# Query loops of the L0_gnn gate: four product buffers, each sum two iterations after its products and between two products, no fold in the last iteration

## The edit

The work of an iteration goes to one of four product buffers: the two of `gate_work`, and two in the ring slot that held the first gate matrix (`Wgh`), which is used up before the loop. That slot goes back to the ring with the last unit (`Wqi`) instead of `Wgh`. The sum of iteration it - 2 now stands between the two products of iteration it. A product no longer waits for the sum that read its buffer. The last iteration has no fold on GpSimd; VectorE sums its 64 queries directly, ahead of the sum of iteration 46, which is now the last.

```diff
@@ -730,6 +730,8 @@
             load(q, ("Wgh", l), dram["L0_gnn_Wg"][0])
             load(q, ("Wqh", l), dram["L0_gnn_Wq"][0])
             load(q, ("Wqi", l), dram["L0_gnn_Wq"][1])
+            at_wgh = [key for slot, key in q.turns].index(("Wgh", l))
+            q.turns.append((q.turns.pop(at_wgh)[0], ("Wqi", l)))
             if l == 0:
                 query_rows_sp(q)
             for name, c, blocks in NODE_ROWS:
@@ -746,6 +748,8 @@
 
         def step_bank(l, step):
             return hidden_bank(l, step % 3 - 1) if step % 3 else 4
+
+        LAST_QI = QB * DC - 2
 
         def gate_bank(o):
             return (6, 7, 4)[o // 2]
@@ -810,7 +814,7 @@
             for f in range(DC - 1):
                 for o in (4, 5):
                     query_product(o, f)
-            pe.wait_ge(*at("qi", (l, QB * DC - 1)))
+            pe.wait_ge(*at("qi", (l, LAST_QI)))
             for o in range(DC):
                 t = query_product(o, DC - 1)
                 if o % 2:
@@ -841,7 +845,7 @@
                       bias=bcol[:, 2, o:o + 1]).then_inc(*mark("alpha", (l, o)))
 
         def tanh_act(a, l, f):
-            a.wait_ge(*at("qi", (l, QB * f + QB - 1)))
+            a.wait_ge(*at("qi", (l, QB * f + QB - 1 if f < DC - 1 else LAST_QI)))
             a.act(gth[:, f, :], qiT[:, f, :], ACT.Tanh).then_inc(*mark("tanh_qi", (l, f)))
 
         def gate_dve(v, l):
@@ -865,7 +869,7 @@
             v.wait_ge(*at("split_lo", (l, TC - 1, 1)))
             for it in range(QB * DC):
                 f, b = divmod(it, QB)
-                w = work[:, it % 2, :]
+                w = gate_products(l, it)
                 for q in range(2):
                     step = 2 * it + q
                     bank = step_bank(l, step)
@@ -873,12 +877,13 @@
                     s4 = PS[:, bank:bank + 2, :].rearrange("p a (n l) -> p (a n) l", l=QL)
                     q4 = bc(qT[:, f, b * QL:(b + 1) * QL].unsqueeze(1), [P, QN // 2, QL])
                     w4 = w[:, q * 1024:(q + 1) * 1024].rearrange("p (n l) -> p n l", l=QL)
-                    if it >= 2:
-                        v.wait_ge(*at("qi", (l, it - 2)))
+                    if it == 2:
+                        v.wait_ge(*at("unit_free", ("Wgh", l)))
                     v.tt(w4, s4, q4, ALU.mult).then_inc(*mark("weighed", (l, step)))
-                if it:
-                    qi_dve(v, l, it - 1)
+                    if q == 0 and it >= 2:
+                        qi_dve(v, l, it - 2)
             qi_dve(v, l, QB * DC - 1)
+            qi_dve(v, l, LAST_QI)
             v.wait_ge(*at("tanh_qi", (l, DC - 2)))
             v.tt(gth[:, 0:5, :], gth[:, 0:5, :], hT[:, 0:5, :], ALU.subtract)
             v.wait_ge(*at("tanh_qi", (l, DC - 1)))
@@ -889,16 +894,30 @@
                 v.then(v.tt(gth[:, o2, :], gth[:, o2, :], galpha[:, o2, :], ALU.mult))
                 v.tt(hT[:, o2, :], hT[:, o2, :], gth[:, o2, :], ALU.add).then_inc(*mark("gated", (l, g)))
 
+
+        def gate_products(l, it):
+            if it % 4 < 2:
+                return work[:, it % 4, :]
+            return unit(("Wgh", l))[:, (it % 4 - 2) * QN * QL:(it % 4 - 1) * QN * QL]
+
         def qi_dve(v, l, it):
             f, b = divmod(it, QB)
-            w = work[:, it % 2, :].rearrange("p (n l) -> p n l", l=QL)
-            v.wait_ge(*at("folded", (l, it)))
-            v.red(qiT[:, f, b * QN:(b + 1) * QN], w[:, :, 0:QL // 4 if it % 2 else QL // 2],
-                  ALU.add).then_inc(*mark("qi", (l, it)))
+            w = gate_products(l, it).rearrange("p (n l) -> p n l", l=QL)
+            if it == QB * DC - 1:
+                v.wait_ge(*at("weighed", (l, 2 * it + 1)))
+                n = QL
+            else:
+                v.wait_ge(*at("folded", (l, it)))
+                n = QL // 4 if it % 2 else QL // 2
+            v.red(qiT[:, f, b * QN:(b + 1) * QN], w[:, :, 0:n], ALU.add).then_inc(*mark("qi", (l, it)))
 
         def gate_pool(g, l):
-            for it in range(QB * DC):
-                w = work[:, it % 2, :].rearrange("p (n l) -> p n l", l=QL)
+            for it in range(QB * DC - 1):
+                w = gate_products(l, it).rearrange("p (n l) -> p n l", l=QL)
                 g.wait_ge(*at("weighed", (l, 2 * it + 1)))
                 n = QL // 2
                 t = g.tt(w[:, :, 0:n], w[:, :, 0:n], w[:, :, n:2 * n], ALU.add)
```

## The program it belongs to

```python
def _gate(h, q, Wg, bg, Wq, bq):
    B, L, F = q.shape
    N = h.shape[0] // B
    h3 = h.reshape(B, N, F)
    hg = jnp.einsum('bnf,gf->bng', h3, Wg[:, :F])
    qg = jnp.einsum('blf,gf->blg', q, Wg[:, F:]) + bg
    attn = jax.nn.sigmoid(hg[:, :, None, :] + qg[:, None, :, :])
    qi = jnp.einsum('bnlf,blf->bnf', attn, q)
    alpha = jax.nn.sigmoid(jnp.einsum('bnf,gf->bng', h3, Wq[:, :F]) + jnp.einsum('bnf,gf->bng', qi, Wq[:, F:]) + bq)
    hn = alpha * jnp.tanh(qi) + (1.0 - alpha) * h3
    return hn.reshape(B * N, F)
```

## The kernel as it stood

| What | Value |
| --- | --- |
| Median of the timed runs | 1969.66 us (1969.59 to 1973.7) |
| The profiled execution: time, span of its trace | 1972.03 us, 1969.9 us |
| 250 to 290 us (first query loop): PE, DVE, ACT, POOL busy | 36.77, 37.37, 23.50, 34.76 of 40 us |
| Granted TensorE clock from 174.9 to 622 us, in both loops | 1.00 (of 2.4 GHz) |
| Busy share of the span: PE, DVE, ACT, POOL | 94%, 36%, 22%, 15% |
| One step on TensorE (six products), one sigmoid of 1024 columns | 1.47 us, 1.01 us |
| One product beside an iteration on TensorE, start to next start | 0.44 us |
| Folds of two iterations on GpSimd, one behind the other | 6.0 us |
| First and last start of a product on VectorE | 174.9 us, 610.5 us |

### One profiled run, no edit

How to read it: one execution, slowest core, us unless ns; L and a number is a source line. 1 busy time by engine, 2 the same in 40 slices (tenths; PEclk the granted TensorE clock), 3 DMA queues, 4 the chain that set the end, 5 groups by cost and what they waited for, 6 DMA issues and landing times.

```text
span 1969.9 us, 25563 instructions
## 1 busy us (share of the span) xinstructions
PE 1843.6 (94%) x11292; PEld 1083.5 (55%) x11292; DVE 704.3 (36%) x1257; ACT 439.1 (22%) x778; POOL 299.1 (15%) x173
## 2 busy tenths in 40 slices
PE   7999998999999999989999998888899999999999
PEld 4665444674446655668765433333456554766666
DVE  4315998109997221145231000001322242133320
ACT  0114555116553111033221000000521010131110
POOL 0003888007884000000000000000000000000000
PEclk9999999999999999987999999999999999999999
DMA  9215000404002677720347999999635236112750
GB/s 371 97 24 174 19 1 6 186 9 160 1 1 98 234 296 300 301 105 17 124 165 273 424 429 428 428 428 428 287 121 221 98 124 273 72 73 75 280 224 17
DMA packets 33792, 364.18 MB, mean 185 GB/s; under 512 B 6797, under 2 KB 10133, under 8 KB 11690
## 3 DMA queue, kind: packets, MB, share of 16 engines
q1 hardware_dynamic: 29568, 358.35, 45.5%
q10 hardware_dynamic: 4106, 4.10, 0.7%
HBM read 356.93 MB, written 0.79 MB: 182 GB/s over the span
## 4 chain that ended last, share of the span: by engine, by line
PE 67%; DVE 11%; DMA 10%; POOL 8%; ACT 1%; issue 1%; SPq 0%; DVEq 0%; ACTq 0%
PE banks L114 65%; POOL gate_work L120 8%; DMA weight_ring<-in_L_ffn_c_fc_dram 7%; DVE gate_work L120 6%; PE banks L117 2%; DVE gate_qiT L134 2%; DMA weight_slot_heads<-in_L_ffn_c_proj_e_dram 1%; DMA weight_ring<-in_L_gnn_W_in_dram 1%; DVE stat L250 1%; DVE xn_tok L125 0%; SPq L154 0%; DMA ident<-in_c_ident_dram 0%; DVE xT L137 0%; ACT gat_E L148 0%; DVE stat L252 0%
## 5 line engine op out<-in xcount | busy, mean ns | idle before, releaser
L120 POOL TENSOR_TENSOR gate_work<-gate_work 128x1024 f32<-128x1024 f32 x144 | 284.2, 1986 | 321.1 <-DVE gate_work L120 317.4
L114 PE MATMUL banks<-gate_sel,gate_rows 96*128 96x512 bf16 x1152 | 278.9, 380 | 28.4 <-DVE gate_work L120 27.0
L114 PE MATMUL banks<-weight_ring,xT 128*128 128x384 f32 x864 | 293.0, 491 | 2.4 <-DVE rgat_xr L137 1.5
L120 DVE TENSOR_TENSOR gate_work<-banks,gate_qT 128x1024 f32<-128x1024 f32 x192 | 226.3, 1220 | 10.9 <-ACT banks L148 1.0
L114 PEld LDWEIGHTS banks<-weight_ring,xT 128*128 128x128 f32 x864 | 162.6, 192 | 111.1 <-issue 11.0
L148 ACT ACTIVATE banks<-banks 128x1024 f32<-128x1024 f32 x192 | 193.3, 1008 | 131.9 <-PE banks L114 131.9
L114 PEld LDWEIGHTS banks<-gate_sel,gate_rows 96*128 96x128 bf16 x1152 | 104.4, 97 | 181.1 <-DVE gate_work L120 74.6
L120 POOL TENSOR_TENSOR stat<-stat 128x1 f32<-128x1 f32 (+1 forms) x23 | 14.5, 631 | 1167.3 <-DVE stat L124 1032.2
L114 PE MATMUL banks<-xT,weight_ring 128*128 128x256 f32 x792 | 183.7, 382 | 2.4 <-ACT x_tok L151 1.6
L114 PEld LDWEIGHTS banks<-xT,weight_ring 128*128 128x128 f32 x792 | 151.1, 192 | 29.8 <-issue 3.0
L114 PE MATMUL banks<-weight_ring,moe_xdT 128*64 128x384 f32 x744 | 126.1, 489 | 23.3 <-DMA weight_ring<-in_L_ffn_c_fc_dram 22.3
(11 more groups left out here) (346 smaller groups left out, 1833.1 us busy)
## 6 DMA issues: line engine op xcount, KB each, us to landing
weight_ring<-in_L_ffn_c_fc_dram SPq DMA_DIRECT2D x31, 2304.0 KB, 25.4
weight_ring<-in_L_ffn_c_proj_e_dram SPq DMA_DIRECT2D x22, 2304.0 KB, 28.8
weight_slot_heads<-in_L_ffn_c_proj_e_dram SPq DMA_DIRECT2D x9, 2304.0 KB, 28.3
weight_ring<-in_L_ffn_w_gate_dram SPq DMA_DIRECT2D x8, 2304.0 KB, 9.2
weight_ring<-in_L_ffn_w_up_dram SPq DMA_DIRECT2D x8, 2304.0 KB, 8.4
weight_ring<-in_L_ffn_w_down_dram SPq DMA_DIRECT2D x8, 2304.0 KB, 9.4
weight_ring<-in_L_ffn_w_dram SPq DMA_DIRECT2D x16, 1152.0 KB, 8.2
weight_ring<-in_L_gnn_W_dram SPq DMA_DIRECT2D x7, 2304.0 KB, 13.7
```

Of the source, the lines that this page charges most:

```text
L114: return self.e.matmul(out, lhsT, rhs, start=start, stop=stop)
L120: return self.e.tensor_tensor(out, a, b, op)
```

## On the chip

Faster: a run takes 1.7% less time than it did.

The changed kernel takes 1937.04 us (median of 4 runs, 1932.65 to 1938.65) against 1969.62 us for the kernel before (4 runs). The ratio is 0.9829, with a 95% interval of 0.9806 to 0.9851: 32.6 us less, the interval being 29 to 38 us. That one microsecond is less than what the kernel's runs differ by; the size of the gain is not.

A forecast was written before the change was run, and what follows sets the result against it. VectorE's order of work was taken to bound the query loops; about 20 us of idle time (26.5 - 5.4 - 1.0) plus 3 us of overlap gave 1969.7 - 23 = 1946.7 us, range 1938 to 1955 us.

The forecast's parts named there:

- Which waits go: VectorE in the query loops: 0.10 us before products after a sum and 0.23 us before every second sum both vanish.
- What bounds the loops: Query loops: VectorE's own order of work bounds them, busy for 37.4 of 40 us; TensorE, ScalarE and GpSimd follow.
- the size of the overlap: VectorE instructions that wait for nothing overlap by 0.09 us; up to 140 places, 12 us possible, 3 us counted.
- the idle time that the trace shows: VectorE's two waits, 10.9 and 15.6 us: 26.5 - 5.4 (loop ends) - 1.0 (first sigmoids), about 20 us gained.
- the further 12 us: Most that overlapping VectorE instructions could add, 0.09 us at up to 140 places; 3 us of it counted.
- Products that meet a late sigmoid: VectorE's products may meet a sigmoid only just ready, so only 3 us of the 12 us overlap was counted.
- the way to the slower side: Query loops: 0.3 us wait for a sigmoid in each of 96 iterations costs 29 us, giving 1976 us; slower: chance 0.04.
- The two waits: VectorE's waits of products for sums, 10.9 us, and of sums for GpSimd's double fold, 15.6 us, together 26.5 us.
- The last fold buys nothing: At each loop's end the 2.68 us wait is off the path, behind TensorE's unbroken products, so removing the fold gains nothing.
- The slot that comes free later: Ring slot freed later delays loads only into a stage starting 20 us after the loop; downstream work just moves forward.

## Looking back

### Why the prediction was wrong

The main cause: VectorE, which sets the pace of the query loops, needs 6.24 us for a pair of iterations instead of 6.96 us. The change freed it from two kinds of wait that together cost 0.72 us a pair: two products that waited for the sum right ahead of them (0.20 us each) and a sum that waited for GpSimd (0.32 us). Over two loops of 48 iterations the gates, from the first step's products to the last query product on TensorE, became 31.5 us shorter, and the kernel went from 1969.6 to 1937.0 us. The forecast was a gain of 23 us, 1946.7 us with a range down to 1938. That the median fell outside the range was a matter of 1 us, which the spread of the runs decides: the same kernel taken once more had a median of 1938.97 us. That the gain was forecast too small does not hang on it: in the traces of both takes of the changed kernel the gates last 417.8 us, against 449.3 us before.

- **Which waits go: right.** The forecast named the 0.10 us between a sum and the product that waited for it, and the 0.23 us in which every second sum waited for GpSimd's double fold. Both are gone from the trace. What bounds the loops was right too: in the first loop TensorE's weight loads still waited 47 times for VectorE's products, 15.2 us in all.
- **The failed step: the size of the overlap.** The forecast took the idle time that the trace shows at its full value (20 us). Of the further 12 us by which instructions that wait for nothing run into each other it counted 3 us, since a product "may then meet a sigmoid that is only just ready". (It calls 3 us a third; a third would be 4 us.) It is nearly all of it: the gates' 31.5 us less 20 leave 11.5 us. With one wait put back, that of a product for the sum right ahead of it, the gates took 18.5 us more for 92 waits, 0.20 us each, where the trace before shows 0.10 us of idle; the kernel took 1956.5 us. The waiting product starts 0.11 us after the sum's end, the free one 0.09 us before it. With all 12 us the forecast's own sum gives 1969.7 - 32 = 1937.7 us, which its range, from 1938 us, just leaves out. The Trainium skill, "Perfetto Trace Analysis", section "DVE / Act Engine Instruction", says that an instruction's reported end is the acknowledgement of its last write, and that the next one may begin to fetch its inputs before that; the trace agrees, with starts 0.09 us ahead of ends. The Trainium skill, "VectorE: DVE Perf Modes", section "The DRAIN you can't avoid", finds a semaphore after each of a chain of VectorE instructions to cost nothing extra. In all kernels here each product and each sum signals a semaphore; what cost 0.20 us was that the next instruction waited on it, and for that the measurement decides.
- **Products that meet a late sigmoid: the reason for the discount did not occur.** From the moment when VectorE frees a bank pair to the end of the next sigmoid in it takes about 2.6 us (1.47 us of TensorE, 1.01 us of ScalarE, and what lies between), and VectorE has two products and at least one sum to do meanwhile, 2 x 1.13 + 0.59 = 2.85 us by their starts. In the loops the products waited 2.3 us in all (1.0 us before), at the loops' first sigmoids only; the additional 1.3 us are most of what the gates' 31.5 us lack to 33.1 us, which 46 pairs at 0.72 us would give. Moving the sums from between the products to behind them left the pair at 6.24 us. So the way to the slower side that the forecast named, 0.3 us of waiting for a sigmoid in each iteration and 1976 us, did not occur either. It was close, though: TensorE's own work for an iteration, with the product beside it, is 3.04 us (below), and VectorE's pace is now 3.12 us.
- **The two waits were added up as if each stood alone.** The forecast did not look at how they depend on each other; its sum holds because the change takes both away, and would not for either alone. With the four buffers alone, and each sum still reading the fold of the iteration before, the kernel took 1962.8 us: the wait for the fold grew from 0.23 to 0.43 us, for it ends with GpSimd: in both kernels the sum starts 3.81 us after the end of the products that GpSimd folds for it. With the fold read two iterations later but the product's wait kept, it took 1956.5 us. In the gates these are 8.6 us and 13.0 us, together 21.6, and both at once give 31.5 us.
- **The last fold buys nothing: right.** With it put back alone the gates took 417.8 us, the same, though VectorE then waits 2.69 us for it: TensorE works off its remaining products all that time.
- **The slot that comes free later costs nothing: right as far as the trace shows.** Of the three weight loads for the first experts, which in the kernel before all went out at the start of the second loop (the last at 454.12 us), the third now goes out behind it, at 581.76 us. The products that read those weights start at 619.9 us, 31.7 us earlier than before, and have 1.1 us of idle time in the whole program, as before.

TensorE near the end of the second loop, after the change (start, duration, operation; a row of 12 is the two steps of an iteration, a row of 2 the product beside it):

```profile
566.84 2.75 PE L114 MATMUL banks<-gate_sel,gate_rows 96*128 96x512 bf16 x12
569.43 0.60 PE L114 MATMUL banks<-gate_qiT,weight_ring 128*128 128x256 f32 x2
570.04 2.76 PE L114 MATMUL banks<-gate_sel,gate_rows 96*128 96x512 bf16 x12
572.64 0.60 PE L114 MATMUL banks<-gate_qiT,weight_ring 128*128 128x256 f32 x2
573.08 2.75 PE L114 MATMUL banks<-gate_sel,gate_rows 96*128 96x512 bf16 x12
```

From 570.04 to 573.08 is an iteration in which TensorE goes on without a gap, 3.04 us. The one ahead of it takes 3.20 us, from 566.84 to 570.04, since TensorE has to wait for a bank pair. The mean is 3.12 us, VectorE's pace.

### What to carry to other kernels

On the engine that sets the pace, take a wait at its full distance in start times: the idle time shown before the waiting instruction plus the overlap that an instruction without a wait has with the one ahead (here 0.10 + 0.09 us, and 0.20 us by the run that put the wait back). If the chance that the overlap is lost hangs on another engine's latency, work that latency out from the trace before discounting it. And of two waits on one engine, the one that ends with another engine grows by what the other saves, so a second buffer and a later reader are worth more together than one by one. A fixed chain behind the loop on another engine hides what is saved at the loop's end, here a wait of 2.7 us.

### What the runs showed of the hardware

- A VectorE instruction on 1024 fp32 elements per partition starts 1.13 us after the one ahead of it, though its reported duration is 1.21 us; behind a wait on that instruction it is 1.32 us (282.89 to 284.21 us in the run with the wait put back). A wait whose event is long past costs nothing: with one for the sum of four iterations ago the pair stayed at 6.24 us.
- How the runs' times spread goes with the granted TensorE clock: the changed kernel took 1932.65 us at a mean of 0.982 and 1943.55 us at 0.975. In the traces it is 1.00 (2.4 GHz) up to the end of the gates in either kernel, and 0.97 on average behind them.
- GpSimd's folds were hardly slower with VectorE fully busy: those of 1024 elements per partition took 2353 and 2354 ns on average, against 2341 ns before.
